# Expert weights loaded per expert instead of per tile, in a vision transformer with 32 routed experts

**Trace summary.** One profiled execution on the slowest core, in us unless ns is written; L12 is line 12 of the kernel. 1 busy time (PEld: TensorE's weight loads), 2 busy tenths in 40 slices (PEclk: granted clock), 3 DMA queues, 4 the chain that ended last, 5 costly groups with the idle time before them and its releaser, 6 DMA issues.

```text
span 667.7 us, 13819 instructions
## 1 busy us (share of the span) xinstructions
PE 562.4 (84%) x4094; PEld 501.2 (75%) x4094; DVE 384.6 (58%) x1168; ACT 188.9 (28%) x420; POOL 186.1 (28%) x203
## 2 busy tenths in 40 slices
PE   4789999797876269989898999989988999899783
PEld 3576586454545159989898999989988998899783
DVE  2565244688886965555555556545555556466417
ACT  0402222658765102222122222222212222122200
POOL 1060002330522212323233333323323233333302
PEclk9999999999997558989899999989989899899977
DMA  9900000000000137878888889979878798789961
GB/s 182 237 16 1 0 1 1 0 1 9 7 5 18 27 107 194 244 210 238 239 230 239 248 251 257 250 197 247 242 221 250 191 259 255 217 245 249 243 196 39
DMA packets 86337, 104.51 MB, mean 157 GB/s; under 512 B 7148, under 2 KB 70341, under 8 KB 86312
## 3 DMA queue, kind: packets, MB, share of 16 engines
q1 hardware_dynamic: 78498, 89.81, 49.2%
q0 software_dynamic: 6576, 13.48, 7.6%
q10 hardware_dynamic: 1238, 0.91, 0.8%
HBM read 96.49 MB, written 7.69 MB: 156 GB/s over the span
## 4 chain that ended last, share of the span: by engine, by line
PE 45%; DMA 25%; DVE 16%; issue 8%; ACT 4%; SPq 1%; DVEq 0%; POOLq 0%
PE ps L442 41%; DMA xg<-xn_dram,fetch 22%; ACT vu_t L915 2%; PE ps L753 2%; DVE vu_t L1270 2%; DMA pixels<-in_x_dram 1%; DMA picks<-picks_dram 1%; DVE total L1543 1%; DVE e_sb L1286 1%; DVE e_max L1284 1%; DVE e_sb L1259 1%; DVE list_sb L1478 1%; SPq L333 1%; DVE e_max L1257 1%; DVE fetch_f L1483 1%
## 5 line engine op out<-in xcount | busy, mean ns | idle before, releaser
L1059 POOL DMA_INDIRECT xg<-xn_dram,fetch x69 | 66.6, 965 | 156.4 <-DVE fetch L1485 118.8
L442 PE MATMUL ps<-xt,ew_even 96*128 96x128 f32 (+1 forms) x816 | 100.6, 280 | 1.5 <-DVE xt L1432 1.5
L442 PEld LDWEIGHTS ps<-xt,ew_even 96*128 96x128 f32 (+1 forms) x816 | 99.4, 197 | 1.9 <-DVE xt L1432 1.9
L1096 POOL DMA_INDIRECT picks_dram<-o_sb,store x66 | 65.7, 995 | 123.4 <-ACT o_sb L985 123.4
L442 PE MATMUL ps<-xt,ew_odd 96*128 96x128 f32 (+1 forms) x792 | 98.0, 281 | 1.0 <-DVE xt L1432 1.0
L442 PEld LDWEIGHTS ps<-xt,ew_odd 96*128 96x128 f32 (+1 forms) x792 | 97.0, 198 | 1.4 <-issue 1.4
L1472 DVE TENSOR_TENSOR place<-slot_rel,cst 98x1024 bf16<-98x1024 f32 x69 | 84.5, 1225 | 2.4
L985 ACT ACTIVATE o_sb<-ps,gate 128x192 f32<-128x192 f32 x66 | 27.8, 421 | 185.4 <-PE ps L442 179.9
L442 PE MATMUL ps<-ew_odd,ht 128*128 128x192 f32 x396 | 75.6, 344 | 0.0
L442 PE MATMUL ps<-ew_even,ht 128*128 128x192 f32 x396 | 75.1, 343 | 0.0
L967 ACT ACTIVATE ht<-ps 128x512 f32<-128x512 f32 x67 | 40.0, 597 | 107.9 <-PE ps L442 106.6
(11 more groups left out here) (227 smaller groups left out, 728.3 us busy)
## 6 DMA issues: line engine op xcount, KB each, us to landing
ew_even<-in_L_ffn_W_dram SPq DMA_DIRECT2D x67, 576.0 KB
ew_odd<-in_L_ffn_W_dram SPq DMA_DIRECT2D x66, 576.0 KB
picks<-picks_dram SPq DMA_DIRECT2D x16, 294.0 KB
pixels<-in_x_dram SPq DMA_DIRECT2D x21, 112.0 KB, 9.4
w_sb<-in_L_tok_w_dram SPq DMA_DIRECT2D x3, 576.0 KB, 13.5
xg<-xn_dram,fetch POOLq DMA_INDIRECT x69
picks_dram<-o_sb,store POOLq DMA_INDIRECT x66
xn_dram<-hn SPq DMA_DIRECT2D x8, 73.5 KB
```

The source lines that it names most:

```text
L442: return pe.matmul(o, lhs, rhs, start=start, stop=stop)
L1059: pool.indirect_dma_start(xg[:, u], None, xn_dram, bass.IndirectOffsetOnAxis(fetch[:, u:u + 1], 0)).then_inc(xg_ready[u], 16)
L1096: pool.indirect_dma_start(picks_dram, bass.IndirectOffsetOnAxis(store[:, r:r + 1], 0), o_sb[:, u], None).then_inc(o_free[u], 16)
```

**Old kernel.**

- time, median of 3 runs: 670.37 us (665.96 to 679.02)
- profiled execution: 669.49 us, span 667.7 us
- TensorE busy / granted clock: 562.4 us, 84% / mean 0.939
- VectorE, ScalarE, GpSimd busy: 384.6, 188.9, 186.1 us
- DMA: 104.51 MB, 86,337 packets
- weight loads into the even and odd buffers: 67 and 66 of 576 KB

**Reference program.**

```python
for g in range(G):
    h = jax.nn.gelu(jnp.einsum('nd,edm->enm', xf, W1[g]) + b1[g][:, None, :], approximate=False)
    o = jnp.einsum('enm,emd->end', h, W2[g]) + b2[g][:, None, :]
    y = y + jnp.einsum('end,ne->nd', o, combine[:, g, :])
```

**Change tried.** The weights are loaded once for each of the 32 experts. The first weight has one buffer, which is reloaded in three pieces of 256 columns, each as soon as the expert's last tile has read it; the second weight has two buffers that alternate by expert. SyncE's code is a plain sequence over the experts without loops or branches: it waits for counts that it reads from a new table of each expert's last tile. TensorE reads the expert of the tile from the table before `up` and before `down`, to work out how many loads to wait for and which buffer to read. The first bias is loaded for all experts in the front part, transposed on TensorE, and added by ScalarE in the Gelu, which takes one instruction per 128 hidden columns (six a tile, not two).

```diff
-        ew1_even, ew2_even = sb("ew1_even", [DC + 1, KC, HIDDEN]), sb("ew2_even", [128, MC, DIM])
+        ew1_sb, ew2_sb = sb("ew1_sb", [DC, KC, HIDDEN]), sb("ew2_sb", [128, 2, MC * DIM])
+        b1_t = sb("b1_t", [128, 2, DC])
...
+            def load_w1(e, piece):
+                cols = slice(piece * PIECE_W, (piece + 1) * PIECE_W)
+                sp.dma_start(ew1_sb[:, :, cols], ew1_v[e][:, :, cols]).then_inc(ew1_ready[piece], 16)
+
+            def load_w2(e):
+                sp.dma_start(ew2_sb[:, e % 2].rearrange("p (k n) -> p k n", n=DIM), ew2_v[e]).then_inc(ew2_ready, 16)
+
+            sp.sem_inc(mm1_done, MC)
+            for piece in range(PIECES):
+                load_w1(0, piece)
+            load_w2(0)
+            sp.wait_ge(ew2_ready, 16)
+            load_w2(1)
...
-                                load_w1(t + 3, ring_pos(j, 3, 2), mm1_done, t * 2 + 4)
-
-                                load_w2(t + 2, ring_pos(j, 2, 2), mm2_done, t + 1)
...
+            for e in range(1, ALL_E):
+                before = sp.value_load(table[0:1, ENDS + e - 1:ENDS + e], min_val=1, max_val=TILES)
+                for piece in range(PIECES):
+                    sp.wait_ge(mm1_done, before * MC + (piece + 1) * (MC // PIECES))
+                    load_w1(e, piece)
+                if e >= 2:
+                    earlier = sp.value_load(table[0:1, ENDS + e - 2:ENDS + e - 1], min_val=1, max_val=TILES)
+                    sp.wait_ge(mm2_done, earlier)
+                    sp.wait_ge(ew2_ready, 16 * e)
+                    load_w2(e)
...
-            def up(u, ms=range(MC)):
+            def up(u, arrived, ms=range(MC)):
                 for m in ms:
-                    o = ps[:, 2 * u + m // 4, (m % 4) * SLOTS:(m % 4 + 1) * SLOTS]
-                    mm(o, ew1_sb[u][0:DC, 0, m * 128:(m + 1) * 128], xt[0:DC, u, 0], True, False)
-                    last = mm(o, ew1_sb[u][:, 1, m * 128:(m + 1) * 128], xt[:, u, 1], False, True)
-                    if m in (3, MC - 1):
-                        last.then_inc(mm1_done, 1)
-
-            def down(u):
+                    if m % (MC // PIECES) == 0:
+                        pe.wait_ge(ew1_ready[m // (MC // PIECES)], arrived)
+                    o = ps[:, 2 * u + m // 3, (m % 3) * SLOTS:(m % 3 + 1) * SLOTS]
+                    for k in range(KC):
+                        last = mm(o, ew1_sb[:, k, m * 128:(m + 1) * 128], xt[:, u, k], k == 0, k == KC - 1)
+                    last.then_inc(mm1_done, 1)
+
+            def down(t, u, buffer):
                 for m in range(MC):
-                    last = mm(ps[:, 6 + u, 0:DIM], ht[:, u, m], ew2_sb[u][:, m], m == 0, m == MC - 1)
+                    pe.wait_ge(ht_ready, t * MC + m + 1)
+                    last = mm(ps[:, 6 + u, 0:DIM], ht[:, u, m], ew2_sb[:, bass.ds(buffer, 1), m * DIM:(m + 1) * DIM].rearrange("p a n -> p (a n)"),
+                              m == 0, m == MC - 1)
                 last.then_inc(mm2_done, 1)
...
-                            u = ring_pos(j, 1, 2)
-                            pe.wait_ge(ew1_ready[u], q * (16 * STEP) + 32 * ((j + 1) // 2 + 1))
-                            up(u)
+                            e = pe.value_load(table[0:1, bass.ds(t + 1, 1)], min_val=0, max_val=ALL_E - 1)
+                            up(ring_pos(j, 1, 2), e * 16 + 16)
...
-                            u = ring_pos(j, 0, 2)
-                            pe.wait_ge(ht_ready, t * 2 + 2)
-                            pe.wait_ge(ew2_ready[u], q * (8 * STEP) + 16 * (j // 2 + 1))
+                            e = pe.value_load(table[0:1, bass.ds(t, 1)], min_val=0, max_val=ALL_E - 1)
+                            pe.wait_ge(ew2_ready, e * 16 + 16)
                             pe.wait_ge(o_ready, t + 1)
-                            down(u)
+                            down(t, ring_pos(j, 0, 2), e % 2)
...
-            def gelu(tile2, u):
-                act.wait_ge(mm1_done, tile2 + 1)
-                act.activation(ht[:, u, 0:4].rearrange("p m s -> p (m s)"), ps[:, 2 * u, 0:4 * SLOTS], ACT.Gelu).then_inc(ht_ready, 1)
-                act.wait_ge(mm1_done, tile2 + 2)
-                act.activation(ht[:, u, 4:MC].rearrange("p m s -> p (m s)"), ps[:, 2 * u + 1, 0:(MC - 4) * SLOTS], ACT.Gelu).then_inc(ht_ready, 1)
-
+            b1_cols = b1_t[:].rearrange("p a c -> p (a c)")
+
+            def gelu(t, u, e):
+                for m in range(MC):
+                    act.wait_ge(mm1_done, t * MC + MC + m // 3 * 3 + 3)
+                    act.activation(ht[:, u, m], ps[:, 2 * u + m // 3, (m % 3) * SLOTS:(m % 3 + 1) * SLOTS], ACT.Gelu,
+                                   bias=b1_cols[:, bass.ds(e * MC + m, 1)]).then_inc(ht_ready, 1)
```

More of the change, by code:

```diff
@@ L39 @@
 TABLE = TILES + RING
+PIECES = 3
+PIECE_W = HIDDEN // PIECES
+ENDS = TABLE + 1
 MAX_STEPS = -(-TOKENS // SLOTS)
@@ L52 @@
               earlier=TC, slot=SLOTS,
-              token=NC * 3, tie_e=EXPERTS * EXPERTS, tie_g=GROUPS * GROUPS, steps=MAX_STEPS, pairs=TILES // 2,
+              token=NC * 3, tie_e=EXPERTS * EXPERTS, tie_g=GROUPS * GROUPS, steps=MAX_STEPS,
               tile=1, spare=2, restart=NC * ALL_E, first=TABLE)
@@ L97, in constants @@
                                  (128, MAX_STEPS)))
-    put("pairs", np.broadcast_to(2 * np.arange(1, TILES // 2 + 1), (128, TILES // 2)))
     put("tile", np.arange(128)[:, None])
@@ L144, in vit_moe_program @@
         hn = sb("hn", [TC, NC, DIM])
-        xt = sb("xt", [DC + 1, 2, KC, SLOTS])
+        xt = sb("xt", [DC, 2, KC, SLOTS])
         stats = sb("stats", [TC, NC, 6])
@@ L167, in vit_moe_program @@
         base = sb_early("base", [TC, DIM])
+        b1_rows = sb_early("b1_rows", [DC, 2, 128])
         patch_t = sb_early("patch_t", [128, QC, TOKENS])
@@ L225, in vit_moe_program @@
         slot_tmp = sb("slot_tmp", [TC, NC, ALL_E])
-        pair_cmp, last_start = sb("pair_cmp", [1, TILES // 2]), sb("last_start", [1, 1])
         owner_cmp = sb("owner_cmp", [TABLE, ALL_E])
         owner = sb("owner", [TABLE, 1])
-        table = sb("table", [1, TABLE + 2], I32)
+        table = sb("table", [1, ENDS + ALL_E], I32)
         slot_rel = sb("slot_rel", [TC, NC])
@@ L240, in vit_moe_program @@
         xg = sb("xg", [SLOTS, 2, DIM])
-        ew1_sb = [ew1_even, sb("ew1_odd", [DC + 1, KC, HIDDEN])]
-        ew2_sb = [ew2_even, sb("ew2_odd", [128, MC, DIM])]
         ht = sb("ht", [128, 2, MC, SLOTS])
@@ L260, in vit_moe_program @@
         ld_pixels = [sem(f"ld_pixels{ch}") for ch in range(CHANNELS)]
-        ld_ln, ld_w13, ld_w2, ld_wqk, ld_beta, ld_router, ld_b2 = (sem(n) for n in (
-            "ld_ln", "ld_w13", "ld_w2", "ld_wqk", "ld_beta", "ld_router", "ld_b2"))
+        ld_ln, ld_w13, ld_w2, ld_wqk, ld_beta, ld_router, ld_b2, ld_b1 = (sem(n) for n in (
+            "ld_ln", "ld_w13", "ld_w2", "ld_wqk", "ld_beta", "ld_router", "ld_b2", "ld_b1"))
         var_ready, std_ready = sem("var_ready"), sem("std_ready")
@@ L298, in vit_moe_program @@
         xg_ready = [sem(f"xg_ready{u}") for u in range(2)]
-        ew1_ready = [sem(f"ew1_ready{u}") for u in range(2)]
-        ew2_ready = [sem(f"ew2_ready{u}") for u in range(2)]
+        ew1_ready = [sem(f"ew1_ready{piece}") for piece in range(PIECES)]
+        ew2_ready, b1_ready = sem("ew2_ready"), sem("b1_ready")
         o_free = [sem(f"o_free{u}") for u in range(2)]
@@ L350, in _ @@
             sp.dma_start(b2_sb[0:ALL_E], eb2.rearrange("g e n -> (g e) n")).then_inc(ld_b2, 16)
+            sp.dma_start(b1_rows[:], eb1.rearrange("g e (m p) -> (g e m) p", p=128).rearrange("(a r) p -> r a p", r=DC)).then_inc(ld_b1, 16)
             ew1_v = ew1.rearrange("g e (k p) m -> (g e) p k m", p=DC)
-            eb1_v = eb1.rearrange("g e m -> (g e) m")
             ew2_v = ew2.rearrange("g e (k p) n -> (g e) p k n", p=128)
-            sp.dma_start(ew1_sb[0][0:DC], ew1_v[0]).then_inc(ew1_ready[0], 16)
-            sp.dma_start(ew1_sb[0][DC:DC + 1, KC - 1, :], eb1_v[0:1]).then_inc(ew1_ready[0], 16)
-            sp.dma_start(ew2_sb[0][:], ew2_v[0]).then_inc(ew2_ready[0], 16)
+            def load_w1(e, piece):
[9 more added lines that the diff above has]
+            load_w2(1)
             for g in range(NC):
@@ L363, in _ @@
                 sp.dma_start(xn_dram[g * TC:(g + 1) * TC, :], hn[:, g, :]).then_inc(xn_stored, 16)
[L365 to L376, removed]
             picks_v = picks_dram[0:PICKS * TOKENS, :].rearrange("(k t) d -> t k d", k=PICKS)
@@ L425, in _ @@
-            sp.wait_ge(ew1_ready[0], after_even)
-            sp.wait_ge(ew1_ready[1], after_others)
+            for e in range(1, ALL_E):
[8 more added lines that the diff above has]
+                    load_w2(e)
@@ new lines, in _ @@
+            lower = sp.value_load(table[0:1, ENDS + ALL_E - EXPERTS - 1:ENDS + ALL_E - EXPERTS], min_val=1, max_val=TILES)
+            n = sp.value_load(table[0:1, TABLE:TABLE + 1], min_val=1, max_val=TILES)
```

(54 more changed lines are left out.)

**Outcome.** Slower: a run takes 5.0% more time than it did.

The kernel became slower: 703.95 us (696.93 to 714.99, 4 runs) against 672.57 us (665.96 to 679.02, 4 runs), a ratio of 1.050 with a 95% interval of 1.041 to 1.059. Some runs of one kernel are slower than its others at a lower granted clock; the ratio is that of 703.95 to 670.37 us, the median of the kernel before without such a run, while the two medians named give 1.047. The profiled execution took 703.05 us, its span is 701.2 us, 33.5 us more than before.

A forecast was written before the change was run, and what follows sets the result against it. The prediction took TensorE to set the tile loop's pace, held up by gathered token rows. It summed 670.4 - 16 (waits) - 4 (clock dips) + 6 (register reads) - 2 (dummy loads) to 654 us, range 632 to 676.

The forecast's parts named there:

- waits for gathers: TensorE's waits for gathered token rows in the tile loop: with roughly half the DMA traffic gone, 16 us less.
- fewer clock dips: Granted clock in the tile loop, 0.93 to 1.00 before: fewer dips were to save 4 us.
- dummy loads: Dummy loads spared by the change: 2 us less.
- register reads: TensorE's two expert-number reads per tile: the one before down shows where the gather is late, 0.1 us a tile, 6 us.
- a gather which falls into a reload stays slow: Gathers sharing DMA engines with an expert's weight reload: these stay slow, the other half should land in time.
- the six Gelus: ScalarE, Gelu in six pieces: perhaps 0.7 us more per tile, but its result is wanted only a tile later.
- the reloads of the single buffer: First weight's buffer, reloaded in thirds, each with about 4 us until needed: no stall expected.
- Front and tail: Stretches before and after the tile loop: they keep their lengths, give or take 2 us.
- strongest way to be slower: Register reads and per-piece waits hold TensorE in every tile, 66 x 0.8 us against 20 won: 703 us.

**Why the forecast had the wrong sign.**

The forecast was 654 us, from 670.4: 16 us off the waits for gathers, 4 us off for fewer clock dips, 2 us for dummy loads, 6 us on for the register reads. Measured were 672.57 us before and 703.95 us after. Point by point:

- The main cause is TensorE's read of the expert number ahead of the down projection. It stands behind the wait for the gathered rows. In tiles where the rows come late it starts only when they are there, and only the 0.40 us of the turn is left to hide it: behind the late turns, those that waited over 0.2 us for their rows, the down projection starts 1.14 us after the start of the turn on average, not 0.26 us. With that one read moved ahead of the list matmuls, and everything else of the change kept, the kernel took 674.31 us; with that one read added to the kernel before, it took 696.82 us against 669.79 us.
- The step that failed is the size given to it. The forecast said that the read shows only in the tiles where the gathered rows are late, and put that at some 0.1 us a tile, 6 us in 66 tiles. The mechanism was named, and its price taken far too low. 27 pauses of over 0.4 us, 0.72 us on average, opened ahead of the down projection; over the loop the pauses there grew by 25.5 us, those ahead of the up projection by 6.5 us. The forecast had leaned on VectorE, where a like read leaves 0.45 us of idle time: at that size 6 us are 13 tiles, under half of the 30 late turns of the kernel before. Both factors were too small. The 0.45 us is only what a copy of 0.42 us in front of it leaves uncovered, so the whole read is longer; and 21 turns were still late. Six more pauses opened behind turns that were not, and no run here tells why.
- Fewer clock dips, minus 4 us, had the wrong sign. A late turn of 1.40 us plus a read of 0.73 us is a longer stretch with little work, and slow down projections (over 2.8 us, where 2.12 us is usual) went from 7 to 11; the time inside the down projections grew by 9.7 us, and the mean granted clock fell from 0.939 to 0.927. With the read moved ahead of the list there were 4 slow down projections.
- Less wait for gathers, minus 16 us, looks nearly right (14.6 us), and in part that is luck. It was to come from half of the late turns being in time; they fell from 30 to 21. With the read alone added to the kernel before and all the traffic kept, that pause fell by 11.4 us, so the gaps by themselves shorten it. With the traffic cut and both reads moved early it fell by 11.2 us (28.6 to 17.4), but 9.5 us came back as longer pauses ahead of the down projection (6.2), the list (1.7) and the up projection (1.6). What of the change makes these, the waits on counts in registers, the wait for each of six Gelus or something else, no run tells apart. That kernel took 669.41 us, no faster than before. That a gather which falls into a reload stays slow did hold in the changed kernel's trace: of its 21 late turns 15 had their gather issued 0.4 to 0.6 us behind the load of a second weight, of the 45 others only 3.
- That the six Gelus would cost 0.7 us a tile and nothing in time held: ScalarE's busy time grew by 53.0 us, 0.8 us a tile, and with the Gelu in two instructions (without the bias) the kernel still took 704.61 us. That the reloads of the single buffer would cause no stall held nearly: ahead of the up projection, the only reader of that buffer, 0.6 us is put down to weights in the changed kernel and 1.2 us with both reads early.
- Front and tail were put at two us either way. The tail is 30.2 us in both. The loop began at 257.68 us, 4.1 us later. It is not shown that the change moved it: the kernel before with the read added, whose front is unchanged, began its loop at 258.40 us, later still. The 2 us for the spared dummy loads, which stood at the end of the loop, show nowhere as a shorter tail.
- The forecast also named its strongest way to be slower: reads and waits that hold TensorE in every tile, 66 times 0.8 us against 20 us won, 703 us. That it met the measured 703.95 us is luck. 0.8 us is near the size of one gap, but the gaps open in 27 of 66 tiles: over the loop the pauses ahead of the two projections grew by 32.0 us and not by 53 us, another 12.8 us went into slower projections, and 14.6 us and not 20 us was won.

By the Trainium skill, "Perfetto Trace Analysis", section "Sequencer Loop", an engine's sequencer pushes engine instructions into a queue, where they wait for their semaphores, while a control instruction starts to execute in microcode. The trace fits this: without the read a late turn has the down projection 0.26 us behind its start on average, and with it 1.14 us. Which part of the engine holds the read back behind a wait that is not yet met, no run here tells apart.

**What to carry to other kernels.**

What a register read on the engine that sets the pace costs depends on where it stands: put it where that engine still has a long stretch of its own work to do, and not right behind the wait that ends last. Here one read a tile cost 27 us behind the wait for the gathered rows; moved to stand between the up projection and the list matmuls it left the changed kernel at 674.31 us, 4.5 us above the kernel before with all else of the change in it. When a term is said to "hide", count the work that it hides behind in the tile where the wait is late, not in the quick one; and don't take a smaller wait as the gain of a change when the same change opens gaps ahead of it.

**What the runs showed of the hardware.**

Two short pauses close together were followed by a lower clock where one of them alone was not. The changed kernel by stretch, around a turn that waited 1.40 us for its rows, with the read's pause of 0.73 us behind it (start and end, length, busy time of TensorE, of its weight loads, VectorE, ScalarE and GpSimd, then granted clock, DMA share, GB/s):

```profile
309.50:312.50 3.00, 3.00 (x32) 2.98 (x31) 1.95 (x6) 1.31 (x4) 1.40 (x2) 1.00 0.81 233
312.50:315.00 2.50, 0.60 (x11) 0.28 (x7) 0.90 (x4) 0.88 (x3) 0.89 (x1) 0.98 0.18 65
315.00:319.00 4.00, 3.77 (x15) 3.77 (x15) 2.36 (x7) 0.02 (x1) 0.07 (x1) 0.59 0.07 25
319.00:322.00 3.00, 3.00 (x35) 2.99 (x34) 0.16 (x1) 1.53 (x5) 1.00 (x1) 1.00 0.26 68
```

From 312.5 to 315 us TensorE was busy for 0.60 us, and in the next 4 us it was granted 0.59 of full speed, so most of them went by at 1.2 GHz; from 319 us on it had 2.4 GHz again. In the kernel before all seven slow down projections followed a single pause of over 1.5 us ahead of the turn, though not every such pause had one behind it (1.83 us at 354.69 us: 2.18 us). In the changed one a pause of 0.75 us and the read's 0.73 us behind it were enough once (a turn at 351.35 us, and a down projection of 3.86 us). Counted over pauses of 0.75 to 1.41 us ahead of the turn: in the kernel before none of 7 had a slow down projection behind it, in the changed kernel 9 of 13, and with only the down projection's read moved early none of 12. By the Trainium skill, "TensorE: Matmul & The Clock Gate", section "HAM oscillation — how this bites in real kernels", waits for a transfer between bursts of matmuls send the next burst off at the lower clock; the trace agrees for most of the long waits, as with 3.71 us for a down projection of 2.12 us behind the wait of 1.40 us.

What stays open: 21 turns of the changed kernel still wait for their gathers, at 111 GB/s where it was 236 (280 to 600 us). 15 of these gathers were issued 0.4 to 0.6 us after the load of an expert's second weight, 576 KB in one piece, and 3 of the 45 that came in time; that the load delays them was not tried.
